# A transformer layer on eight cores: part of the output projection among the last pair's attention slots, and another order of the first loads

**Profile.** How to read it: one execution, slowest core, us unless ns; L and a number is a source line. 1 busy time by engine, 2 the same in 40 slices (tenths; PEclk the granted TensorE clock), 3 DMA queues, 4 the chain that set the end, 5 groups by cost and what they waited for, 6 DMA issues and landing times.

```text
span 2370.9 us, 29341 instructions; the slowest of 8 cores (2363.6 to 2370.9 us)
## 1 busy us (share of the span) xinstructions
PE 2202.8 (93%) x11456; PEld 1104.7 (47%) x11456; DVE 870.1 (37%) x1562; ACT 441.3 (19%) x640; POOL 127.1 (5%) x196
## 2 busy tenths in 40 slices
PE   2999999999996369999999999999999988999999
PEld 2646556556644124444444444444444433444444
DVE  4635555555554434412223213521412385000000
ACT  3633332332331210311111111111111100000000
POOL 0000000000000150000000000000000100000000
PEclk9999999999998579999999999999999999999999
DMA  8355545554547436544444444444444545575661
GB/s 216 125 87 104 90 85 97 89 94 86 93 76 175 106 69 107 181 80 77 71 72 71 74 79 79 71 72 71 74 78 80 83 87 89 76 146 90 134 114 54
DMA packets 189944, 225.48 MB, mean 95 GB/s; under 512 B 156272, under 2 KB 156400, under 8 KB 174832
## 3 DMA queue, kind: packets, MB, share of 16 engines
q0 software_dynamic: 24576, 142.62, 34.8%
q1 hardware_dynamic: 165232, 80.98, 14.5%
HBM read 303.26 MB, written 16.78 MB: 135 GB/s over the span
## 4 chain that ended last, share of the span: by engine, by line
PE 83%; DVE 7%; DMA 5%; ACT 2%; issue 2%; DVEq 0%; SPq 0%; ACTq 0%; POOLq 0%
PE pfd L531 18%; PE pfd L533 18%; PE pfd L564 17%; PE pfd L390 7%; PE pfd L377 7%; PE pfd L502 5%; PE pfd L380 4%; DMA arena<-arena 4%; PE pfd L464 3%; PE pfd L448 3%; DVE arena L790 2%; DVE arena L734 2%; ACT arena L634 1%; DVE arena L792 1%; DMA arena<-x 1%
## 5 line engine op out<-in xcount | busy, mean ns | idle before, releaser
L531 PE MATMUL pfd<-arena 128*128 128x512 bf16 x2048 | 777.4, 380 | 5.3 <-ACT arena L644 4.9
L533 PE MATMUL pfd<-arena 128*128 128x512 bf16 x2048 | 777.4, 380 | 0.0
L564 PE MATMUL pfd<-arena 128*128 128x512 bf16 x2048 | 446.6, 381 | 16.5 <-DVE arena L792 16.4
L783 DVE TENSOR_TENSOR arena<-arena,pfd 128x512 bf16<-128x512 bf16 x128 | 88.0, 688 | 640.4 <-ACT arena L667 640.4
L564 PEld LDWEIGHTS pfd<-arena 128*128 128x128 bf16 x2048 | 201.1, 98 | 261.8 <-issue 23.2
L531 PEld LDWEIGHTS pfd<-arena 128*128 128x128 bf16 x2048 | 200.6, 98 | 247.8 <-issue 7.0
L533 PEld LDWEIGHTS pfd<-arena 128*128 128x128 bf16 x2048 | 200.6, 98 | 242.2 <-issue 1.4
L390 PE MATMUL pfd<-arena 128*128 128x256 bf16 x2048 | 236.4, 274 | 5.4 <-ACT arena L606 4.6
L377 PE MATMUL pfd<-arena 128*128 128x512 bf16 x1024 | 231.3, 381 | 2.7 <-DMA arena<-wk 2.7
L634 ACT ACTIVATE arena<-pfd,arena 128x256 bf16<-128x256 f32 (+7 forms) x128 | 156.3, 1221 | 391.1 <-DVE arena L734 343.6
L667 ACT ACTIVATE arena<-pfd 128x512 bf16<-128x512 f32 x128 | 76.5, 597 | 773.8 <-PE pfd L533 773.8
(11 more groups left out here) (55 smaller groups left out, 954.2 us busy)
## 6 DMA issues: line engine op xcount, KB each, us to landing
arena<-w POOLq DMA_DIRECT2D x64, 1024.0 KB, 8.1
arena<-w POOLq DMA_DIRECT2D x64, 512.0 KB, 6.7
arena<-x SPq DMA_DIRECT2D x16, 1024.0 KB, 6.8
arena<-wv POOLq DMA_DIRECT2D x8, 1024.0 KB, 9.3
arena<-wk POOLq DMA_DIRECT2D x8, 1024.0 KB, 9.8
arena<-wq POOLq DMA_DIRECT2D x8, 1024.0 KB, 8.8
arena<-wo POOLq DMA_DIRECT2D x4, 2048.0 KB, 14.7
arena<-x POOLq DMA_DIRECT2D x4, 2048.0 KB, 20.2
```

The costliest lines, as they stand in the source:

```text
L531: e.matmul(pf(2 * (n % 2)), w[:, dc * 128:(dc + 1) * 128], rhs, start=(dc == 0), stop=(dc == NDC - 1))
L533: ins = e.matmul(pf(2 * (n % 2) + 1), w[:, D + dc * 128:D + (dc + 1) * 128], rhs, start=(dc == 0), stop=(dc == NDC - 1))
L564: ins = e.matmul(pf(4 * half + q), hid[place[block_order[4 * part + i]]][:, half * 512 + q * 128:half * 512 + (q + 1) * 128], ring[c % n_r ...
```

**Timings so far.**

| what | value |
|---|---|
| median of 3 runs | 2377.28 us |
| profiled execution, its time | 2372.46 us |
| profiled execution, its span | 2370.9 us |
| TensorE matmul busy | 2202.8 us (93%) |
| VectorE / ScalarE busy | 870.1 / 441.3 us |
| 0 to 20 us: TensorE busy | 0.00 us |
| 20 to 40 us: TensorE busy | 1.87 us |
| 760 to 780 us: TensorE busy, granted clock, DMA share | 0.99 us, 0.50, 0.97 |
| 780 to 800 us | 8.23 us, 0.59, 0.21 |
| 840 to 860 us | 4.94 us, 0.59, 0.37 |

**Task.**

```python
x = query                                   # (4, 2048, 2048) float32
h = layernorm(x)
q, k, v = (h @ w + b for the three weights) # 16 heads of 128
w = softmax(causal(q @ k.T / sqrt(128)))    # per head
x = x + (w @ v) @ w_o + b_o                 # the output projection, w_o 2048 x 2048
h = layernorm(x)
hidden = fwht(silu(h @ W1.T) * (h @ W3.T))  # 8192 wide, Walsh-Hadamard transform
x = x + hidden @ W2.T
```

**Modification.** The tables of biases become one, some buffers move, and the x buffers of the prologue grow from 4 to 7. SyncE's queue begins with x alone; the constants go to ScalarE's queue; the first weights wait for tiles of x. In slots 112 to 127, TensorE runs "partials": heads 0 to 13 of the output projection for column blocks 0 and 1, in halves of 7 matmuls. VectorE adds each partial sum to x + b_o. After the slots, blocks 0 and 1 need only heads 14 and 15, whose weights are held apart (wo_tail). Nine of the 32 groups go ahead of the last weighted sum.

```diff
+def partial_units(u):
+    each = (0, 1, 2, 2, 2, 3, 3, 3)
+    first = 16 * (u // 8) + sum(each[:u % 8])
+    return list(range(first, first + each[u % 8]))
+
+def projection_order():
+    out = []
+    for t in range(NQC):
+        out += [(2, t), (0, t), (1, t)]
+    return out + [(3, t) for t in range(NQC)]
...
 # SyncE
-            load_x(0)
-            e.dma_start(out=identb[:, :], in_=idb_h[:, :]).then_inc(d_const, 16)
...
-            load_x(2)
-            load_x(3)
+            for tc in range(n_x):
+                load_x(tc)
...
 # GpSimd
                 if g == 0:
+                    e.wait_ge(d_x[0], 16)
                     e.dma_start(out=wv_s[:, :], in_=wv_h[rows, :]).then_inc(d_wv, 16)
+                    e.wait_ge(d_x[2], 16)
...
                 e.dma_start(out=wk_s[:, :], in_=wk_h[rows, :]).then_inc(d_wk, 16)
+                if g == 0:
+                    e.wait_ge(d_x[6], 16)
...
             e.wait_ge(p_v, 16 * NG)
-            for db in range(4):
-                e.dma_start(out=x1_3[:, :, db * 512:(db + 1) * 512],
-                            in_=x_own[:, :, 0, db * 512:(db + 1) * 512]).then_inc(d_xres[db], 16)
...
-            e.wait_ge(p_av, 2 * NH - 1)
-            e.dma_start(out=wo_sv[1][:, :], in_=wo_h[128:256, :]).then_inc(d_wo[1], 16)
+            for k in range(4):
+                load_own(k, 0, 2 * k, 2 * k + 2)
             e.dma_start(out=wo_sv[1][:, :], in_=wo_h[128:256, :]).then_inc(d_wo[1], 16)
+            for k in range(2):
+                load_own(4 + k, 1, 4 * k, 4 * k + 4)
+            e.wait_ge(d_bob[0], 16)
+            for k in range(4):
+                e.wait_ge(d_xres[k], 16)
+                add_bias(0, 2 * k, 2 * k + 2)
+            e.wait_ge(p_av, 4 * (NG - 1))
+            e.dma_start(out=bob_s[1][:, :], in_=bob_h[:, 1024:2048]).then_inc(d_bob[1], 16)
+            for k in range(2):
+                e.wait_ge(d_xres[4 + k], 16)
+                add_bias(1, 4 * k, 4 * k + 4)
+            e.wait_ge(p_part, 8)
+            e.dma_start(out=wo_sv[0][:, :], in_=wo_h[256:384, :]).then_inc(d_wo[0], 16)
             for db in range(2, 4):
+                load_own(4 + db, db, 0, NQC)
+            e.wait_ge(d_bob[1], 16)
+            e.wait_ge(d_xres[6], 16)
+            add_bias(2, 0, NQC)
+            e.wait_ge(p_part, 16)
+            e.dma_start(out=wo_sv[1][:, :], in_=wo_h[384:512, :]).then_inc(d_wo[1], 16)
+            e.wait_ge(d_xres[7], 16)
+            add_bias(3, 0, NQC)
...
 # TensorE
-            e.wait_ge(d_const, 96)
+            e.wait_ge(d_ident, 16)
...
+            def partial(f):
+                n = f // 2
+                db, t = n // 8, n % 8
...
+                    if t == 0:
+                        e.wait_ge(d_wo[db], 16)
...
+                for hc in range(7 * (f % 2), 7 * (f % 2) + 7):
+                    ins = e.matmul(pf(4 + n % 2), attnT[:, hc * TQ + t * 128:hc * TQ + (t + 1) * 128],
+                                   wo_sv[db][:, hc * 512:(hc + 1) * 512], start=(hc == 0), stop=(hc == 13))
...
             for U in range(8 * NH):
-                units = fills(U % 16) if it < NG else []
+                units = fills(U % 16) if U // 16 + 1 < NG else partial_units(U % 16)
                 logits(U)
                 for f in units[0:2]:
-                    fill(it, f)
+                    fill_any(U, f)
                 if s == 6:
                     weighted_values(U // 8, 0)
                 if U > 2 and s == 2:
                     weighted_values(U // 8 - 1, 1)
...
+            for m in range(9):
+                project(m)
             weighted_values(NH - 1, 1)
...
-            for db in range(4):
-                e.wait_ge(d_wo[db % 2], 16 * (db // 2 + 1))
-                for t in range(NQC):
...
+            for m in range(9, 32):
+                project(m)
+                if m >= 26:
+                    ln2_transposes(m - 26)
```

More of the change, by code:

```diff
@@ L107, in build_nc @@
     wo_h = nc.dram_tensor("wo", [4 * 128, 16 * 512], F32, kind="ExternalInput").ap()
-    bq_h = nc.dram_tensor("bq", [128, 16], F32, kind="ExternalInput").ap()
-    bk_h = nc.dram_tensor("bk", [128, 16], F32, kind="ExternalInput").ap()
+    bqkv_h = nc.dram_tensor("bqkv", [128, 48], F32, kind="ExternalInput").ap()
     bob_h = nc.dram_tensor("bob", [128, D], F32, kind="ExternalInput").ap()
-    bv_h = nc.dram_tensor("bv", [128, 16], F32, kind="ExternalInput").ap()
     w13_h = nc.dram_tensor("w13", [NHB * 128, 2 * D], F32, kind="ExternalInput").ap()
@@ L118, in build_nc @@
     x1_hbm = nc.dram_tensor("x1_spill", [TQ, D], F32, kind="Internal").ap()
+    wo_tail_src = wo_h.rearrange("(d p) n -> p d n", p=128)
+    out_order = projection_order()
     x_own = x_h.rearrange("(t w p) n -> p t w n", w=2, p=128)
@@ L158, in build_nc @@
         h128_s = view(256, BF16, 128)
-        bq_s = view(512, F32, 16)
-        bk_s = view(576, F32, 16)
-        bv_s = view(640, F32, 16)
+        bqkv_s = view(512, F32, 48)
+        bq_s, bk_s, bv_s = (bqkv_s[:, 16 * i:16 * (i + 1)] for i in range(3))
         eps_col = view(704, F32, 1)
@@ L175, in build_nc @@
         rs2 = view(2432, F32, NQC)
[L178 to L182, removed]
+        kT_g = [view(192 * KB, BF16, 2 * T), view(4 * KB, BF16, 2 * T)]
+        qT_g = [view((12 + 4 * i) * KB, BF16, 2 * TQ) for i in range(2)]
+        v_g = [view((20 + 8 * i) * KB, BF16, NTC * 256) for i in range(2)]
+        pr = [view((36 + 4 * i) * KB, BF16, T) for i in range(3)]
+        ptT = [view(48 * KB, BF16, 8 * 512), view(56 * KB, BF16, 16 * 512)]
         ptT3 = [ptT[i].rearrange("p (c q) -> p c q", q=512) for i in range(2)]
@@ L191, in build_nc @@
         mask_sb = view(200 * KB, F32, 256)
-        xrow = [view(136 * KB + 8 * KB * i, F32, D) for i in range(4)]
+        xrow = [view(at * KB, F32, D) for at in (136, 144, 152, 160, 56, 64, 4)]
+        n_x = len(xrow)
         xln = pr
-        bob_s = view(4 * KB, F32, D)
+        bob_s = [view(202 * KB, F32, 1024), view(20 * KB, F32, 1024)]
+        wo_tail = view(12 * KB, BF16, 2 * 2 * 512)
         x1 = view(72 * KB, F32, NQC * D)
@@ L216, in sem @@
             return es.enter_context(nc.semaphore(name))
-        d_const = sem("d_const")
-        d_x = [sem(f"d_x{i}") for i in range(4)]
+        d_ident, d_const = sem("d_ident"), sem("d_const")
+        d_x = [sem(f"d_x{i}") for i in range(n_x)]
         d_wq, d_wk, d_wv = sem("d_wq"), sem("d_wk"), sem("d_wv")
@@ L223, in build_nc @@
         d_pt = [sem(f"d_pt{i}") for i in range(4)]
-        d_bob, d_x1out = sem("d_bob"), sem("d_x1out")
-        d_xres = [sem(f"d_xres{i}") for i in range(4)]
+        d_bob, d_x1out = [sem(f"d_bob{i}") for i in range(2)], sem("d_x1out")
+        d_wotail = sem("d_wotail")
+        d_xres = [sem(f"d_xres{i}") for i in range(8)]
         d_w13 = [sem(f"d_w13_{i}") for i in range(4)]
@@ L231, in build_nc @@
         p_ln1, p_kq, p_v, p_qk = sem("p_ln1"), sem("p_kq"), sem("p_v"), sem("p_qk")
+        p_part = sem("p_part")
         p_av, p_o, p_ln2 = sem("p_av"), sem("p_o"), sem("p_ln2")
@@ L241, in build_nc @@
         v_v, v_mask, v_max, v_rl, v_scale = sem("v_v"), sem("v_mask"), sem("v_max"), sem("v_rl"), sem("v_scale")
-        v_attn = sem("v_attn")
+        v_attn, v_part = sem("v_attn"), sem("v_part")
         v_x1, v_bn, v_mv, v_rs2, v_ap2 = sem("v_x1"), sem("v_bn"), sem("v_mv"), sem("v_rs2"), sem("v_ap2")
@@ L252, in load_x @@
             def load_x(tc):
-                e.dma_start(out=xrow[tc % 4][:, :],
-                            in_=x_h[tc * 128:(tc + 1) * 128, :]).then_inc(d_x[tc % 4], 16)
-            load_x(0)
-            e.dma_start(out=identb[:, :], in_=idb_h[:, :]).then_inc(d_const, 16)
[L258 to L263, removed]
-            load_x(2)
-            load_x(3)
-            for tc in range(4, NTC):
-                e.wait_ge(v_ap1, tc - 3)
-                e.wait_ge(a_ap1, tc - 3)
+                e.dma_start(out=xrow[tc % n_x][:, :],
+                            in_=x_h[tc * 128:(tc + 1) * 128, :]).then_inc(d_x[tc % n_x], 16)
+            for tc in range(n_x):
+                load_x(tc)
+            for tc in range(n_x, NTC):
+                e.wait_ge(v_ap1, tc - n_x + 1)
+                e.wait_ge(a_ap1, tc - n_x + 1)
                 load_x(tc)
@@ L272, in _ @@
                 grp = s // 4
-                if U == 16 * (NG - 1) + 8:
-                    e.dma_start(out=bob_s[:, :], in_=bob_h[:, :]).then_inc(d_bob, 16)
+                if U == 16 * (NG - 1) - 8:
+                    e.dma_start(out=bob_s[0][:, :], in_=bob_h[:, 0:1024]).then_inc(d_bob[0], 16)
                 e.wait_ge(v_scale, U + 1)
@@ L321, in _ @@
             e.dma_start(out=wo_sv[0][:, :], in_=wo_h[0:128, :]).then_inc(d_wo[0], 16)
-            e.wait_ge(p_v, 16 * NG)
-            for db in range(4):
-                e.dma_start(out=x1_3[:, :, db * 512:(db + 1) * 512],
-                            in_=x_own[:, :, 0, db * 512:(db + 1) * 512]).then_inc(d_xres[db], 16)
-            e.wait_ge(d_bob, 16)
```

(143 more changed lines are left out.)

**Estimate beforehand.** It took TensorE to wait on the last pair's chain of transposes, reductions and exponentials, and on x at the start. Gains of 48.8 - 5 + 10 + 8 - 15 = 47 us and 16 us: 2377 - 47 - 16 = 2314 us, range 2282 to 2350.

**Effect.** Run time went down by 0.54%.

The changed kernel takes 0.9946 of the time before, with a 95% interval of 0.9928 to 0.9964: some 13 us faster, where 63 were forecast. Executions in which the cores of one die ran at a lower granted clock are left out of every comparison here. Of the other 16 the median is 2360.5 us (2353.3 to 2377.2), against 2375.4 us for 17 of the kernel before. In the profiled one the span is 2351.9 us, against 2370.9 before.

What follows compares the result with a forecast made beforehand.

Steps and rivals of the forecast that it cites:

- moved matmuls in the slots' waits, less what they stretch: Last pair's sixteen slots: 224 output projection matmuls, 48.8 us, move into the slots, less 5 us charged for stretching them.
- nine projections over the tail: Between 852 and 864 us: nine projections cover the last transpose and what surrounds it, 10 us of the 12 us.
- more clock: Last pair: a busier TensorE should be granted more clock for its logits and weighted sums, some 8 us gained.
- burst in the middle of the pair: Middle of the last pair: second half of wo and 4 MB of x, partly under slots, cost perhaps 15 us.
- burst at the pair's start: Last pair: a transposing DMA of 30.69 us, queued with 8 MB of x; the sum counts no change for it.
- start: Kernel's start: with x first, TensorE starts some 20 us earlier, but the transfers remain; 16 us counted.
- the way to be slower: Last pair: mid-pair burst stalls transposes 30 us or more, units at half clock stretch slots, nothing hidden: 2385 us; slower 0.03.

**Why the prediction was wrong.**

The main cause: the change moved a second burst of loads, 2 MB of wo and 4 MB of x, into the middle of the last pair of heads, where the transposing DMAs of the probabilities share the DMA engines with it. TensorE then waits 21 to 31 us a second time, in the place of the waits that the moved matmuls had filled. With that burst alone left out the kernel took 2339.7 us instead of 2360.5; with the burst at the pair's start left out too it took 2302.6. These two kernels leave out data that the layer needs: they price the bursts and are no versions to use.

The sum against the two profiled executions (us gained; the slowest core of each):

| term | counted | measured |
|---|---|---|
| moved matmuls in the slots' waits, less what they stretch | 43.8 | 33.1: waits for exponentials 39.4 to 8.5, a wait of 2.2 for a transpose gone |
| nine projections over the tail | 10 | 4.7: 13.5 of waiting to 8.8 |
| more clock | 8 | 3.0: all time outside the waits |
| burst in the middle of the pair | -15 | -30.6 |
| burst at the pair's start | 0 | -2.2: 28.2 to 30.4 |
| start | 16 | 9.5, and 1.1 more up to the last pair |

That is 63 counted and 18.6 measured, with 19.0 between the two spans. The largest single difference, 15.6 us, is the burst in the middle.

Point by point:

- **The matmuls fit into the slots: right in kind, counted too high.** Putting 48.8 us of matmuls into the slots, less 5, was to gain 43.8 us. TensorE's waits for exponentials fell from 39.4 to 8.5 us. They were 39.4 us in all, so no more than that could be filled there. How far the units stretch a slot was not measured by itself.
- **More clock for a busier TensorE: some 8 us forecast, 3.0 found.** All of TensorE's time outside its waits fell by 3.0 us in this stage. The granted clock in two of the stage's stretches of 20 us was 0.83 and 0.99 where it had been 0.59 and 0.50. But around the two waits for transposes it was 0.70 and 0.53, then 0.50 and 0.66.
- **A burst in the middle of the pair costs perhaps 15 us: the step that failed most.** I had seen that a burst stalled the transposes for some 30 us, and took half of it as hidden under slots. What I had named as the way to be slower, a stall of 30 us or more, came true: 36 us in the chain, 30.6 us of waiting. Leaving it out gained 20.8 us by the medians of the slowest core, and 27.3 us by the median over all cores (2347.8 to 2320.5). There is little to hide under: the weighted sum of a head's second half comes in the third slot of the next head, and the exponential of that slot needs a buffer that the same transposes free. The units that follow the waiting weighted sum in TensorE's program did not run ahead of it: in the trace TensorE ran no matmul at all from 820 to 840 us.
- **The burst at the pair's start was left out of the sum as unchanged: its wait did not shrink, and its transpose became longer.** 4 MB of x and 2 MB of wo replaced 8 MB of x. The long transpose of the chain went from 30.69 to 43.53 us in the profiled cores, and TensorE's longest wait from 28.2 to 30.4 us there. I read this as some of the missing gain; no run separates wo from x in that burst.
- **A term that was missing: 8.8 us.** VectorE's scaling of the last slot took 10.52 us, while GpSimd ran its eight adds of 1.2 us each. With the adds held until the scaling was done, it took 0.75 us and TensorE's wait was gone. It stands just where nine projections were to cover the tail: they did cover its wait for a transpose, 12.4 us, but this one came back, and 4.7 us were gained where 10 were counted. On three other cores of the same execution a scaling earlier in the pair took 7.0 us beside eight adds, and TensorE waited 7.2 us for the exponential behind it. On SBUF, the Trainium skill's page "SBUF — State Buffer", section "SBUF: two separate sides", says that GpSimd and VectorE's faster modes share a pair of ports as an exclusive lock: the instruction that starts first has it for its whole length, and the other is fully blocked. The trace agrees that one was blocked, 10.52 against 0.75 us; it does not agree on the rest, for the block lasted eight instructions, and VectorE's record starts first, at 880.57 us against 880.74.
- **The start: 16 us forecast, 9.46 us in the trace, 7.6 with the start alone.** TensorE's first matmul came at 16.16 us instead of 37.63, as forecast. But the third to fifth tiles of x were reached only at 18.74, 27.68 and 34.94 us, with the first two weights, issued at 7.29 and 19.19 us, loading beside them. TensorE was busy for 10.21 of the 20 us from 20 to 40, at a granted clock of 0.83. Only from about 42 us on was it nearly always busy, so less than half of the head start was kept.
- **The slowest core decides.** The waits behind bursts differ by core. Over the executions measured, the median over cores fell from 2369.7 to 2347.8 us, 22 us, but the slowest core fell by about 15. Before, the slowest core lay some 5 us above the median core, and now it lies 11.

By the median over cores, the sum reads: start -7.5, the moved matmuls with the first burst only -41.7 (2362.2, from one execution, to 2320.5), the second burst +27.3. The gain was there, and two thirds of what the matmuls brought were given back.

On the DMA engines, the Trainium skill's page "DMA: Bandwidth & Descriptors", section "Queues, rings and completion order", says that each engine takes packets from the queues that have work in turn. The trace does not settle it: beside the second burst 2912 packets of the transposes' queue had 10.5% of the time, and 1200 of the loads' queue 84.8%, and the order of single packets was not read. That the transposes wait because the engines are shared is read from these shares; that the loads make them wait is shown by leaving the loads out.

**What to carry to other kernels.**

When work is moved into a stretch, its operands' loads move with it: list what else in that stretch goes through the DMA engines and sits on the chain, and charge a burst at the wait that it causes, less the few slots of slack, not at its bytes. Count for the moved work no more than the waits that it can fill (39.4 us here, not the 48.8 of the work). Fill only helps if it can be issued while the wait lasts; here, behind a blocked weighted sum, it did not run. Before giving an engine off the path work at a new time, see which instruction of another engine it will overlap, and judge the sum on the slowest core where waits vary.

**What the runs showed of the hardware that was not expected.**

- A transposing DMA, 3.7 us in median from issue to landing with both bursts left out, took 36 us beside 6.29 MB of loads. Both loads did it: 2 MB of the projection's weights, which are converted on the way, cost 8.2 to 8.8 us of waiting alone, and 4 MB of x 11.7 to 22.3.
- The wait behind the same burst differs between cores of one execution, 25.9 to 51.9 us with the first burst only. Why is open; it was not tried.
- Eight GpSimd adds in a row held one VectorE instruction for all eight, 10.52 us, not for one of them, and so on every core. But beside 32 adds in a row in the kernel before, no scaling took more than 1.79 us. What decides between the two is open.
